# Negated maxima as rows of the second score product, exps over two banks, and reordered neighbours

**Profiler page.** The page is one execution under the profiler, slowest core; times in us unless marked ns, Lnnn a source line. Parts: engine busy times, 40 slices in busy tenths (PEclk is TensorE's granted clock), DMA queues, the critical chain, the costliest instruction groups (busy, mean ns, idle before and its releaser), DMA issues.

```text
span 567.8 us, 14805 instructions
## 1 busy us (share of the span) xinstructions
PE 515.0 (91%) x5368; PEld 376.4 (66%) x5369; DVE 406.5 (72%) x874; ACT 231.2 (41%) x438; POOL 214.2 (38%) x296
## 2 busy tenths in 40 slices
PE   4698889999999999999999999999999999999856
PEld 1487757657787576675777577757765778667545
DVE  4757766876967665387698769876987697856564
ACT  3345456323654216642174217421742175224521
POOL 6000137704760011870297029712971297001000
PEclk9799989999999999999999999999999999999979
DMA  7940003310421000312030204130303030000000
GB/s 249 344 135 3 1 2 119 88 45 16 128 77 46 0 0 14 108 32 108 0 122 31 109 0 122 29 110 0 122 29 111 0 122 16 1 1 14 1 2 14
DMA packets 18659, 35.08 MB, mean 62 GB/s; under 512 B 1660, under 2 KB 1760, under 8 KB 18636
## 3 DMA queue, kind: packets, MB, share of 16 engines
q1 hardware_dynamic: 18636, 34.78, 19.2%
HBM read 33.14 MB, written 1.64 MB: 61 GB/s over the span
## 4 chain that ended last, share of the span: by engine, by line
PE 59%; DVE 17%; issue 14%; ACT 3%; DMA 3%; POOL 1%; DVEq 1%; SPq 1%; POOLq 0%; ACTq 0%
PE psK L1097 9%; PE psB L1078 8%; PE psS L1097 7%; PE psK L1216 6%; PE psK L1225 4%; PE psA L1066 4%; DVE tile_max L884 3%; PE psS L1358 3%; DVE marked L866 2%; DVE near L856 2%; PE psS L1299 2%; DMA ctx<-in_ctx 2%; PE psS L1246 2%; DVE lre L790 1%; POOL ctx_lo L447 1%
## 5 line engine op out<-in xcount | busy, mean ns | idle before, releaser
L447 POOL TENSOR_TENSOR ctx_lo<-ctx,ctx_hi 128x256 f16<-128x256 f32 x168 | 120.3, 752 | 10.9 <-DVE ctx_hi L714 10.9
L503 POOL TENSOR_TENSOR diag<-strip,ident_half 128x128 f32<-128x128 f32 x32 | 20.2, 634 | 177.9 <-ACT strip L567 177.9
L575 ACT ACTIVATE u_hi<-psA 128x400 f16<-128x400 f32 x28 | 14.1, 504 | 108.8 <-PE psA L1066 108.8
L1097 PE MATMUL psK<-ctx_hi 128*128 128x256 f16 (+1 forms) x165 | 53.2, 323 | 0.1
L1097 PE MATMUL psK<-ctx_hi,ctx_lo 128*128 128x256 f16 (+1 forms) x165 | 53.1, 322 | 0.0
L1097 PE MATMUL psK<-ctx_lo,ctx_hi 128*128 128x256 f16 (+1 forms) x165 | 53.1, 322 | 0.0
L884 DVE TENSOR_REDUCE tile_max<-psS 100x4 f32<-100x512 f32 x48 | 30.9, 686 | 24.9 <-PE psS L1246 24.5
L797 DVE TENSOR_TENSOR u_lo<-psA,u_hi 128x400 f16<-128x400 f32 x28 | 16.0, 572 | 40.9 <-ACT u_hi L575 40.9
L1097 PE MATMUL psS<-ctx_hi 128*128 128x128 f16 (+1 forms) x176 | 44.2, 273 | 0.0
L1097 PE MATMUL psS<-ctx_hi,ctx_lo 128*128 128x128 f16 (+1 forms) x176 | 44.2, 272 | 0.0
L1097 PE MATMUL psS<-ctx_lo,ctx_hi 128*128 128x128 f16 (+1 forms) x176 | 44.1, 272 | 0.0
(11 more groups left out here) (288 smaller groups left out, 1336.2 us busy)
## 6 DMA issues: line engine op xcount, KB each, us to landing
ctx<-in_ctx SPq DMA_DIRECT2D x23, 768.0 KB, 4.8
ctx<-in_ctx SPq DMA_DIRECT2D x7, 512.0 KB
xq<-in_x SPq DMA_DIRECT2D x8, 200.0 KB
xr<-in_x SPq DMA_DIRECT2D x8, 200.0 KB
out<-pts SPq DMA_DIRECT2D x8, 200.0 KB
ctx<-in_ctx SPq DMA_DIRECT2D x21, 72.0 KB
k_stash<-in_L_xattn_Wq SPq DMA_DIRECT2D x1, 1024.0 KB, 9.2
k_stash<-in_L_xattn_Wk SPq DMA_DIRECT2D x1, 1024.0 KB, 11.5
```

What stands on the lines that cost most here:

```text
L447: piece = pool.tensor_tensor(ctx_lo[0:rows, i + t, cols], landing(c, o)[0:rows, t, cols], ctx_hi[0:rows, i + t, cols], ALU.subtract)
L503: pool.tensor_tensor(diag[:, i * P:i * P + P], strips[i][:, 0:P], ident_half[:], ALU.mult).then_inc(diag_ready, 1)
L1097: last = nc.tensor.matmul(strip_banks[k % 2][:, 0:D - k * P], left[:, c, k * P:k * P + P], right[:, c, k * P:D], start=i + j == 0, stop=False)
```

**Starting point.**

- Time, median of 3 runs: 571.24 us (570.27 to 571.38)
- The profiled execution: time, span: 569.54 us, 567.8 us
- TensorE matmul busy (PE): 515.0 us, 91%
- VectorE busy (DVE): 406.5 us, 72%
- ScalarE busy (ACT): 231.2 us, 41%
- GpSimd busy (POOL): 214.2 us, 38%
- Short matmuls that subtract the maximum (L1303), both banks: 33.1 us (24.9 and 8.2)
- Score products (L1299), four groups: 65.1 us (24.4, 24.4, 8.2, 8.1)
- PV (L1312): 19.0 us
- TensorE idle before the graph product L1078: 7.4 us: adjT 3.9, u_lo 3.5
- Mean granted TensorE clock: 0.985 of full speed

**Computes.**

```python
# per batch b (8 batches), 32 heads of 16; ctx is 1444 x 512, x is 100 x 512
Q = (x @ Wq.T + bq).reshape(B, L, 32, 16)
K = (ctx @ Wk.T + bk).reshape(B, S, 32, 16);  V = (ctx @ Wv.T + bv).reshape(B, S, 32, 16)
scores = einsum('blhd,bvhd->bhlv', Q, K) / 4
scores = where(mask != 0, scores, -inf)
attn = softmax(scores)
z = x + (einsum('bhlv,bvhd->blhd', attn, V).reshape(B, L, 512) @ Wo.T + bo)
points = layernorm(z) * ln_g + ln_b                 # 100 x 512 per batch
# graph part: each of the 512 columns of ctx is a point of 1444 coordinates
sq = sum(ctx * ctx, axis=1)
d2 = sq[:, :, None] + sq[:, None, :] - 2 * einsum('bdn,bdm->bnm', ctx, ctx)
idx = top_k(-d2, 8)
for i in range(4):
    p = leaky_relu(points, 0.01)
    g = p gathered at idx
    points = (side[i] @ p + (side[i] @ g).sum over the 8 neighbours) / 9 + points
```

**Modification.**

- The four short matmuls per group go. The negated row maximum, divided by 16 x 65504, is written 16 times into those 64 rows of the second query operand that stood for the other half of a head pair, and the K operand of that product, k_cur, holds 65504 in the same rows. GpSimd copies K's leads into k_cur for each tile, in two copies ahead of v_cur. Before, those rows held the query's rests against K's rests, a term that falls away.
- The maxima are widened to max_16 on VectorE, turned by eight matmuls during the strips and negated there, instead of one transpose behind the strips. In the first batch these steps follow one another.
- psA with psB, and psS0 with psS1, become two double banks; one exp covers both banks of a pair, 4 per tile instead of 8. PV of group 0 is placed before the last pair of scores, the others follow in order 0 to 7.
- u_lo of graph block 0 is computed before the tail is stacked, and both PV banks are cleared before the neighbours.
- TensorE reads the tile count of the next batch before the output product and the other table entry behind it.
- The shares of the strips between the graph blocks are shifted.

```diff
-        SHARES = (40, 8, 6, 4, 12, 8, 14, 8, 12, 8)
+        SHARES = (40, 8, 6, 4, 10, 12, 13, 9, 11, 8)
...
-        psA, psB = bank("psA"), bank("psB")
-        psS = [bank("psS0"), bank("psS1")]
+        psAB = es.enter_context(nc.psum_tensor("psAB", [P, 2, D], F32))
+        psSS = es.enter_context(nc.psum_tensor("psSS", [P, 2, D], F32))
+        psA, psB = psAB[:, 0, :], psAB[:, 1, :]
+        psS = [psSS[:, 0, :], psSS[:, 1, :]]
...
-        s_banks = [*psS, psA]
+        s_pairs = [psSS, psAB]
+        NP = NG // 2
...
+        def count_of(eng, b):
+            return eng.value_load(table[0:1, bass.ds(b, 1)], min_val=1, max_val=TILES)
+
+        def before_of(eng, b):
+            return eng.value_load(table[0:1, bass.ds(b + B, 1)], min_val=0, max_val=(B - 1) * TILES)
...
-            pool.memset(neg_maxT[:], 0.0)
+            pool.memset(k_cur[:], K_ONE)
...
                 with pool.Fori(0, n) as s:
                     pool.wait_ge(v_ready, before + s + 1)
+                    pool.wait_ge(s_done, (before + s) * NP)
+                    pool.tensor_copy(k_cur[half_rows(0), :, 0, :], k_two[half_rows(0), bass.ds(s, 1), :, 0, :].rearrange("p s t n -> p (s t) n")).then_inc(k_cur_ready, 1)
+
+                    pool.wait_ge(k_cur_ready, (before + s) * 2 + 1)
+                    pool.tensor_copy(k_cur[half_rows(1), :, 1, :], k_two[half_rows(1), bass.ds(s, 1), :, 1, :].rearrange("p s t n -> p (s t) n")).then_inc(k_cur_ready, 1)
+                    pool.wait_ge(k_cur_ready, (before + s) * 2 + 2)
                     pool.wait_ge(pv_done[1], before + s)
                     pool.tensor_copy(v_cur[:, :, 0:HD], v_stash[:, bass.ds(s, 1), :].rearrange("p t (h d) -> p (t h) d", d=HD)).then_inc(v_cur_ready, 1)
                 if not last:
...
                 sc.activation(sq_half[:], psA[:], ACT.Copy).then_inc(sq_ready, 1)
                 with sc.Fori(0, n) as s:
 
-                    sc.wait_ge(pv_done[1], before + s)
+                    sc.wait_ge(p_ready, (before + s) * NP)
                     sc.activation(mask_cur[:], mask_col[:, bass.ds(s * B + b, 1)], ACT.Copy).then_inc(mask_cur_ready, 1)
                     sc.wait_ge(mask_cur_ready, before + s + 1)
-                    for g in range(NG):
-                        sc.wait_ge(s_done, (before + s) * NG + g + 1)
-                        sc.activation(probs[:, g * GH:g * GH + GH, :].rearrange("p h l -> p (h l)"), s_banks[g % len(s_banks)][:, 0:GH * L], ACT.Exp,
+                    for q in range(NP):
+                        sc.wait_ge(s_done, (before + s) * NP + q + 1)
+                        sc.activation(probs[:, q * 2 * GH:(q + 1) * 2 * GH, :].rearrange("p (e h) l -> p e (h l)", e=2), s_pairs[q % 2][:, :, 0:GH * L], ACT.Exp,
                                       bias=mask_cur[:], scale=SCALE / QK_UP ** 2).then_inc(p_ready, 1)
                 if not first:
...
             def query_rests(c):
 
                 v.wait_ge(q_hi_ready, c * KC + KC)
-                for src in range(2):
-                    for dst in range(2):
-                        v.scalar_tensor_tensor(q_two[1][half_rows(dst), src::2, :],
-                                               q_bank[half_rows(src), 0:KC * L].rearrange("p (t l) -> p t l", l=L), QK_UP / W_UP,
-                                               q_two[0][half_rows(src), src::2, :], ALU.mult, ALU.subtract).then_inc(q_lo_ready, 1)
+                for e in range(2):
+                    v.scalar_tensor_tensor(q_two[1][half_rows(e), e::2, :],
+                                           q_bank[half_rows(e), 0:KC * L].rearrange("p (t l) -> p t l", l=L), QK_UP / W_UP,
+                                           q_two[0][half_rows(e), e::2, :], ALU.mult, ALU.subtract).then_inc(q_lo_ready, 1)
+
+            def maxima_rows(c):
+
+                v.wait_ge(maxT_done, c + 1)
+                for e in range(2):
+                    v.tensor_scalar(q_two[1][half_rows(1 - e), e::2, :], psK[1][half_rows(1 - e), 0:KC * L].rearrange("p (t l) -> p t l", l=L), -1.0, None,
+                                    ALU.mult).then_inc(neg_max_ready, 1)
 
             def query_rests_diag(c):
-                v.wait_ge(q_lo_ready, c * KC + KC)
+                v.wait_ge(q_lo_ready, c * 2 + 2)
+                v.wait_ge(neg_max_ready, c * 2 + 2)
                 for j in range(GH):
                     v.tensor_scalar(q_diag[1][:, :, j, :], q_two[1][:], head_rows[:, j:j + 1], None, ALU.mult).then_inc(q_diag_lo_ready, 1)
...
-            query_rests_diag(0)
...
+
+                v.wait_ge(row_max_ready, before + n)
+                v.tensor_scalar(max_16[:], row_max[:].unsqueeze(2).to_broadcast([L, NH, HD]), 1.0 / (HD * K_ONE), None, ALU.mult).then_inc(max_16_ready, 1)
+                if first:
+                    maxima_rows(b)
+                    query_rests_diag(b)
                 if not first:
                     graph_start(b - 1)
                     near_difference(b - 1, KC - 1)
                     near_marks(b - 1, KC - 1)
-                    stack_tail(b)
                 for k in range(BLOCKS):
                     if not first:
                         graph_lo(b - 1, k)
                     if k == 0 and not first:
+                        stack_tail(b)
                         query_leads_diag(b)
                     if k == 1 and not first:
+                        maxima_rows(b)
                         query_rests(b)
                     if k == 2 and not first:
                         query_rests_diag(b)
@@ -913,17 +940,17 @@
                     if not first:
                         graph_add(b - 1, k)
 
-            def neighbours(b, first, last):
+            def neighbours(b, first, last, in_first):
 
 
                 tiles = None
-                v.wait_ge(maxT_done, b + 1)
-
-                if not first:
-                    v.wait_ge(o_done, b)
-                v.tensor_scalar(neg_maxT[0:NH, :], psK[1][0:NH, 0:L], -1.0, None, ALU.mult).then_inc(neg_max_ready, 1)
-                v.wait_ge(neg_max_ready, b + 1)
+                v.wait_ge(neg_max_ready, b * 2 + 2)
                 v.memset(psK[1][:, 0:KC * L], 0.0).then_inc(pv_cleared, 1)
+                if first:
+                    v.wait_ge(v_ready, in_first)
+                else:
+                    v.wait_ge(strip_ready, b * KC + KC - 1)
+                v.memset(psK[0][:, 0:KC * L], 0.0).then_inc(pv_cleared, 1)
                 def result():
...
                     near_difference(b, at)
-                    if at == 0:
-                        v.memset(psK[0][:, 0:KC * L], 0.0).then_inc(pv_cleared, 1)
...
+            def maxima_turned(b, tiles):
+
+                pe.wait_ge(max_16_ready, b + 1)
+                pe.wait_ge(k_ready, tiles * 2)
+                for t in range(KC):
+                    for e in range(2):
+                        g = 2 * t + e
+                        last = nc.tensor.matmul(psK[1][half_rows(1 - e), t * L:t * L + L],
+                                                max_16[:, g * GH:g * GH + GH, :].rearrange("l h r -> l (h r)"),
+                                                ident_16[0:L, 0:L], start=True, stop=True)
+                last.then_inc(maxT_done, 1)
...
+                        if j == 0:
+                            maxima_turned(b, before + n)
                         if j in ADJACENCY:
                             adjacency(b - 1, ADJACENCY[j])
                         if j in GRAPH_R:
                             graph_r(b - 1, GRAPH_R[j])
 
-                pe.wait_ge(row_max_ready, before + n)
-
-                pe.wait_ge(k_ready, (before + n) * 2)
-                nc.tensor.transpose(psK[1][0:NH, 0:L], row_max[:], ident[0:L, 0:L]).then_inc(maxT_done, 1)
-
+                if first:
...
@@ -1286,33 +1323,45 @@
                     at = before + s
 
                     pe.wait_ge(max_done, (before + n) * NG)
-                    pe.wait_ge(neg_max_ready, b + 1)
                     pe.wait_ge(q_diag_lo_ready, (b + 1) * KC)
                     pe.wait_ge(q_diag_hi_ready, (b + 1) * KC)
-                    for g in range(NG):
-
-                        scores = s_banks[g % len(s_banks)]
-                        pe.wait_ge(p_ready, at * NG + max(g + 1 - len(s_banks), 0))
-                        if scores is psA:
+
+                    def scores(q):
+
+                        pair = s_pairs[q % 2]
+                        pe.wait_ge(p_ready, at * NP + max(q - 1, 0))
+                        if q == 1:
                             pe.wait_ge(sq_ready, b + 1)
-                        for part in range(2):
-                            nc.tensor.matmul(scores[:, 0:GH * L], k_two[:, bass.ds(s, 1), g // 2, g % 2, :].rearrange("p s n -> p (s n)"),
-                                             q_diag[part][:, g].rearrange("p h l -> p (h l)"), start=part == 0, stop=False)
-                        for j in range(GH):
-                            h = g * GH + j
```

(61 more changed lines are left out.)

**Forecast.** TensorE and ScalarE pace the scores, ScalarE after the change; a GpSimd, load and VectorE chain paces what follows. Minus 3.4, 1.5 and 2.8, plus 3.5, 0.7 and 2, gives minus 1.5 us: 569.7 us, range 565.8 to 573.8.

**Outcome.** The kernel now needs 1.2% more time.

The kernel after takes 577.84 us (median of 9 runs), the kernel before 570.59 us over the same series: a ratio of 1.0115 with a 95% interval of 1.008 to 1.015, so it is 1.2% slower. One of the nine runs of the kernel after, 581.56 us, counts as slow and does not enter the ratio. The profiled executions have spans of 576.6 and 567.8 us; the difference, 8.8 us, is what the traces can divide.

A forecast was written before the change was run, and what follows sets the result against it.

The forecast's parts named there:

- the way to the slow side: GpSimd's K copies run against VectorE's casts, take 2.4 us, delay load and every one-tile tail by 1.9 us: 575.7 us.
- after 0.4 us of slack the tail loses about 0.7 us, 3.5 us in five batches: One-tile batches' tail: GpSimd's two K copies, 1.2 us, ahead of v_cur delay ctx_lo and the load; plus 3.5 us.
- the table read: Crossings between batches: the parted table read saves 0.4 us in each of 7, 2.8 us in all.
- any gain in the scores: Scores of the five one-tile batches: the gain from dropping the short matmuls should not arrive there.
- Strips: Strips: max_16 adds 0.65 us, plus eight small matmuls; new shares and earlier u_lo remove 0.5: plus 0.1, seven times.
- Extra tiles: Batches with several tiles: about 0.85 us less for each of the 4 extra tiles, 3.4 us.
- Four exps: Scores on ScalarE: an exp over two banks takes about 0.95 us, four 3.8 us, against 4.1 before.
- a last tile: Last tile of the 3 batches with several tiles: 0.5 us less each, 1.5 us.
- The first batch: First batch, behind row_max: max_16, turning, negation and q_diag_lo in a row add 2 us.

**Why the prediction was wrong.**

The prediction was 569.7 us, 0.3% faster, with a range of 565.8 to 573.8 us; measured were 577.84 us, 1.2% slower. The mechanism that decided was in it, as a cost to be outweighed and as the way to the slow side (575.7 us); its size and that of most other terms were wrong.

**The main cause.** GpSimd makes two copies of K in front of v_cur, so that the remainders ctx_lo start later, these release the third load of ctx later, and VectorE converts that load in program order in front of the context's rests, which TensorE needs for the output product. Added alone to the kernel before, the two copies took it from 570.21 to 579.21 us. With the copies kept and only the conversion moved out of the way, the kernel after fell from 577.84 to 563.18 us, of which 2.4 us come from the move in any case (567.42 against 569.83 us in the kernel before). With the two copies made on ScalarE instead, which left the load early, it took 570.82 us. So the late load costs 11 to 12 us, more than the change loses as a whole; without it the change gains about 4 us.

**The step that failed: "after 0.4 us of slack the tail loses about 0.7 us, 3.5 us in five batches".** The tail runs from GpSimd's last diagonal product of a batch (`diag`, L511) to TensorE's first transposes of the next. The copies were taken for 1.2 us; they delay ctx_lo by 1.55 us. In the one-tile batch of the timeline the first takes 1.33 us, beside a cast of VectorE that runs until 343.91, and the second 0.61 us. The copy of v_cur, whose 1.34 us were paid for the same collision before, then takes 0.61 us. From the start of ctx_lo to the issue of the load it took 4.93 us instead of 4.18, for the same six pieces. So the load was issued 2.31 us later, counted from the last diagonal product, not 1.2. Besides, VectorE needs 1.5 us from the start of the conversion to that of the rests (1.2 before), as it reads its table entries in between. TensorE's turning of the rests came 1.50 us later, not 0.7 (nor 0.8, which is what 1.2 less 0.4 gives). In the five batches with one tile the tail grew from between 17.09 and 17.35 us to between 17.91 and 19.12 us, by 5.7 us in all, though about 0.75 us were saved at the end of each by the table read; without that saving it is about 9.4 us (an estimate, 5.7 plus five times 0.75), against the 3.5 us of the prediction. With the conversion out of the way the tail is 15.45 to 15.56 us: 2.4 to 3.7 us per one-tile batch hang on the load. That is also less than before by more than the table read, so the one-tile batches, for which the prediction gave up any gain in the scores, do gain something beyond the table read once nothing waits for the load.

On the collision, the Trainium skill, page "SBUF — State Buffer", section "Who interferes with whom", says that a VectorE instruction in a mode that uses both port pairs contends with GpSimd, and that whichever was issued first keeps the shared pair for its whole length while the other is blocked. The trace agrees: the first copy overlapped the cast for 0.87 us and took 1.33 us, the second, without a cast beside it, 0.61 us.

**Strips: plus 0.7 us predicted for seven batches, plus 3.3 us measured.** Meant is the stretch from the first transposes of a batch to its last diagonal product, most of it products of ctx with itself. max_16, the widened maxima, was taken for 0.65 us and takes 0.43 to 1.43 us. In four of the eight batches it runs while GpSimd adds the bias rows, and takes 1.37 to 1.43 us; in one it takes 0.73 us, and in three, without the bias rows, 0.43 us. In this stretch the kernel after needs 0.8 to 1.1 us more in the four batches (40.66 instead of 39.59 us in one of them), and 0.2 us more to 0.3 us less in the other three. In the batch with 40.66 us TensorE's wait of 0.5 us for u_lo, a float16 rest in the graph block, is gone, one of 0.93 us behind max_16 has come, and the eight matmuls:

```profile
314.74 1.42 DVE L919 TENSOR_SCALAR max<-row_max 100x512 f16<-100x512 f32 x1
...
316.08 1.64 DVE L804 SCALAR_TENSOR_TENSOR lre<-pts 100x512 f32<-100x512 f32 x1
...
317.87 1.10 PE L1092 MATMUL psAB<-sideT,lre 100*128 100x100 f32 x8 [0.93 <-DVE lre L804]
...
318.90 0.37 PE L1217 MATMUL psK<-ident,max 100*64 100x100 f16 x8
```

The wait of 3.5 us for u_lo in seven batches, which the new shares and the order were to remove, did go: no such line is left among the waits. The wait for adjT stayed at 3.9 us. The wait behind max_16 is not the whole: with the conversion moved, max_16 took 0.83 us in batches 4 to 6, that wait was gone, and the stretch still took 40.52 to 40.54 us, against 39.34 to 39.37 us of the kernel before with the same move. Of those 1.2 us, 0.78 us are a wait for q_max of VectorE that the latter does not have; what else makes them up stays open.

**Extra tiles: 3.4 us predicted for the four, 1.65 us measured.** In the batch with three tiles the exps of consecutive tiles start 5.88 us apart (219.39, 225.27), before 6.07 (215.47, 221.54); from the second to the third tile it is 5.88 us again, before 6.06. In the last batch the step fell from 6.11 to 5.80 us, in the first from 6.81 to 5.84. TensorE has two pairs of banks only: the third pair of scores waits for the first exp, and ScalarE stands idle before the third and fourth exps (0.21 and 0.17 us) and 1.51 us between tiles, where PV of the last pair and the next scores follow one another. Four exps span 3.97 us, not 3.8. In a one-tile batch the stretch from the first score product to the end of PV fell from 5.80 to 5.55 us, half of the 0.5 us that were put down for a last tile.

**The table read: 0.4 us predicted for each crossing, 0.75 us measured.** The gap in front of the next batch's transposes fell from 0.99 us to 0.24 us (a one-tile batch before and one after):

```profile
355.69 0.60 PE L1198 MATMUL psK<-ident,ctx_hi 128*128 128x128 f16 x4 [0.99 <-issue]
...
301.41 0.60 PE L1236 MATMUL psK<-ident,ctx_hi 128*128 128x128 f16 x4 [0.24 <-issue]
```

The sum of these waits fell by 5.9 us, where 2.8 us were predicted.

**The first batch: plus 2 us predicted, plus 2.1 us measured.** From the last row_max to the first exp it took 3.77 us before:

```profile
72.39 0.29 DVE L896 TENSOR_TENSOR row_max<-row_max,tile_max 100x32 f32<-100x32 f32 x1
...
76.16 0.59 ACT L670 ACTIVATE probs<-psS,mask_cur 128x400 f32<-128x400 f32 x1 [1.29 <-PE psS L1303]
```

It takes 5.88 us now, with these steps in a row:

```profile
73.71 0.28 DVE L916 TENSOR_TENSOR row_max<-row_max,tile_max 100x32 f32<-100x32 f32 x1
74.03 0.43 DVE L919 TENSOR_SCALAR max<-row_max 100x512 f16<-100x512 f32 x1
...
74.59 0.55 PE L1217 MATMUL psK<-ident,max 100*64 100x100 f16 x8 [4.40 <-DVE max L919]
...
75.18 1.18 DVE L848 TENSOR_SCALAR q_two_lo<-psK 64x400 f16<-64x400 f32 x2 [0.72 <-PE psK L1217]
...
76.46 1.44 DVE L855 TENSOR_SCALAR q_diag_lo<-q_two_lo,head_rows 128x800 f16<-128x800 f16 x4
...
79.59 0.93 ACT L684 ACTIVATE probs<-psSS,mask_cur 128x800 f32<-128x800 f32 x1 [1.72 <-PE psSS L1343]
```

Another 1.3 us of the first batch's difference lie ahead of the first diagonal product, which starts at 71.70 instead of 70.39 us, and look like scatter. With the conversion moved, or with the copies on ScalarE, the kernel after has the same code up to there, and the product starts at 70.84 and 69.52 us.

Put together, the gains were over-estimated where ScalarE had become the limit, and the table read was under-estimated. The delay on the chain through GpSimd, the load and VectorE decided the sign; the longer strips added to it.

**What to carry to other kernels.**

An engine that is idle 62% of the time, as GpSimd here, can still be the wrong place for a new copy: look at what its next work releases, here a load, and at which engine consumes that in program order in front of something urgent. Where a load is only just in time, count its slack before adding 1 us upstream, and place its consumer behind the urgent work; then the same change was worth about 4 us instead of costing 7.3. An instruction's duration should be taken from the place where it will run: the second and the first of two equal copies took 0.61 and 1.33 us, and one widening 0.43 or 1.42 us, by what the neighbour engine did meanwhile.

**What the runs showed of the hardware.**

Around TensorE's waits for the context's rests the granted clock fell to 0.50 (1.2 GHz), and only in some of the batches. In batches 4 and 5 it fell 1.29 and 0.78 us after waits of 2.34 and 2.11 us had ended, in batch 6 0.23 us before the end of one of 2.15 us; behind waits of 2.26 and 2.38 us in batches 1 and 3 it did not fall. For batch 4, by windows of the kernel after (window, length, TensorE busy, granted clock, DMA share, GB/s):

```profile
358.50:359.50 1.00, 1.00 (x5) 0.82 0.96 373
359.50:362.50 3.00, 3.00 (x23) 0.50 0.04 15
362.50:363.50 1.00, 1.00 (x20) 0.97 0.61 186
```

TensorE had stood idle from about 355.5 to 357.85 and was busy again when the clock fell. Yet the next stretch from the first transposes to the last diagonal product took 40.47 us, and the one before it, at full clock, 40.66 us: in the slower one TensorE's wait behind max_16 was 0.36 instead of 0.93 us, which took up part of the loss. Counted from batch to batch, the stretch from batch 3 to 4 lay wholly at full clock and had grown by 1.9 us (58.81 against 56.94 us), as much as the next two with their low-clock parts (58.77 and 58.91 us). Over the eight runs that enter the ratio the kernel after spreads from 572.79 us at a mean clock of 0.985 to 580.73 us at 0.967, the kernel before from 568.48 to 572.32 us. At the same mean clock of 0.979 one run of the kernel after took 575.27 us, and runs of the kernel before 569.83 to 571.36 us. What part of the median's 7 us is the clock's is left open; the batch times show that most of the loss needs no slower clock.
